# An FFN with earlier and chunked first tiles, a later sum of the softmax, and a later copy of the down weights

**Profiler page.** The page is one execution under the profiler, slowest core; times in us unless marked ns, Lnnn a source line. Parts: engine busy times, 40 slices in busy tenths (PEclk is TensorE's granted clock), DMA queues, the critical chain, the costliest instruction groups (busy, mean ns, idle before and its releaser), DMA issues. The chain is left out here.

```text
span 4029.1 us, 61264 instructions
## 1 busy us (share of the span) xinstructions
PE 3757.5 (93%) x22658; PEld 1726.6 (43%) x22853; DVE 3034.4 (75%) x4931; ACT 1711.7 (42%) x3085; POOL 2231.5 (55%) x1419
## 2 busy tenths in 40 slices
PE   3599999999999999999999999999999999999999
PEld 2243454334543445343444335433454344534344
DVE  9877787677866688667877778767786668866787
ACT  2166423653246622555226542356323552255522
POOL 1288523984258832687228852398425883268722
PEclk9699999999999999999999999999999999999999
DMA  4211101011011110101101110101101111011110
GB/s 164 79 35 33 53 22 36 17 42 47 24 30 29 36 45 19 40 26 33 48 24 36 33 53 19 38 17 41 48 24 31 29 36 45 19 38 27 33 48 22
DMA packets 106593, 152.83 MB, mean 38 GB/s; under 512 B 28176, under 2 KB 55568, under 8 KB 106128
## 3 DMA queue, kind: packets, MB, share of 16 engines
q1 hardware_dynamic: 106256, 148.49, 11.9%
HBM read 76.28 MB, written 19.66 MB: 24 GB/s over the span
## 5 line engine op out<-in xcount | busy, mean ns | idle before, releaser
L570 DVE TENSOR_REDUCE mx<-R 128x1 f32<-128x512 f32 x2080 | 1332.1, 685 | 567.3 <-PE R L662 561.0
L1191 ACT ACTIVATE arena<-SC 128x512 f32<-128x512 f32 x1344 | 747.8, 603 | 337.7 <-PE SC L1437 335.7
L1508 PE MATMUL SC<-wgu,split 128*128 128x512 f16 (+1 forms) x3456 | 715.9, 361 | 11.3 <-DVE split L1335 11.3
L1090 POOL TENSOR_TENSOR wd<-wd,arena 128x1024 f32<-128x1024 f32 x208 | 485.8, 2359 | 23.7 <-ACT arena L1191 22.6
L1116 POOL TENSOR_TENSOR arena<-arena,sc_h 128x704 f32<-128x704 bf16 (+2 forms) x136 | 176.1, 1312 | 577.0 <-DVE arena L495 577.0
L1508 PEld LDWEIGHTS SC<-wgu,split 128*128 128x128 f16 x3456 | 337.4, 98 | 345.6 <-DVE split L1335 13.2
L1191 ACT ACTIVATE wd<-SC 128x512 f32<-128x512 f32 x704 | 401.4, 604 | 195.9 <-PE SC L1437 185.6
L662 PE MATMUL R<-ks_even,qs_even 96*128 96x512 bf16 x1056 | 400.8, 395 | 57.1 <-issue 43.0
L1232 ACT ACTIVATE arena<-SC,gain 128x512 f32<-128x512 f32 (+1 forms) x192 | 125.0, 651 | 769.6 <-PE R L1508 396.2
L642 PE MATMUL R<-xT,wqkv 128*128 128x512 bf16 x1501 | 395.4, 381 | 28.9 <-DVE xT L557 14.8
L662 PE MATMUL R<-arena 96*128 96x512 bf16 x1024 | 373.8, 381 | 14.6 <-DVE xT L557 8.8
(11 more groups left out here) (138 smaller groups left out, 5332.1 us busy)
## 6 DMA issues: line engine op xcount, KB each, us to landing
x<-n_L_attn_embeddings_dram SPq DMA_DIRECT2D x136, 256.0 KB, 2.8
wd<-wd_kept SPq DMA_DIRECT2D x32, 512.0 KB, 5.1
out_dram<-x SPq DMA_DIRECT2D x64, 256.0 KB, 2.0
ks_even<-split SPq DMA_DIRECT2D x204, 64.0 KB, 2.0
qs_even<-split SPq DMA_DIRECT2D x408, 32.0 KB, 1.8
arena<-split SPq DMA_DIRECT2D x192, 64.0 KB, 2.0
arena<-split SPq DMA_DIRECT2D x384, 32.0 KB, 1.8
wd<-wd_kept SPq DMA_DIRECT2D x16, 384.0 KB, 6.9
```

The lines of the kernel that those rows point to most:

```text
L570: nc.vector.reduce_max(mx[:, j:j + 1], ring_of(ring, job)[:, :], AX_X).then_inc(max_done, 1)
L1090: nc.gpsimd.tensor_tensor(acc[u % 2][i], first, probs_of(s)[:, hs, :], ALU.add).then_inc(pool_sum, 1)
L1191: nc.scalar.activation(probs_of(s)[:, hd, :], SC[e % SLOTS][:, :], ACT.Exp, scale=SCALE).then_inc(exp_done, 1)
L1508: last = nc.tensor.matmul(GU[kk % 2][which][:, 0:w], xhT[i % 2][:, part_x * KH + k, :], wgu[:, part_w * KH + k, which * I + first:which * ...
```

**Timings so far.**

| what | value |
|---|---|
| time, median of 3 runs | 4034.84 us (4033.22 to 4035.09) |
| the profiled execution's own time | 4030.72 us |
| its span | 4029.1 us |
| TensorE matmul busy | 3757.5 us (93%) |
| VectorE busy | 3034.4 us (75%) |
| GpSimd busy | 2231.5 us (55%) |
| ScalarE busy | 1711.7 us (42%) |
| stretch 0 to 200 us (prologue), TensorE busy in its five 40 us | 5.42, 11.87, 24.51, 19.20, 24.71 us |
| stretch 0 to 200 us (prologue), VectorE busy in its five 40 us | 37.18, 38.48, 38.38, 32.10, 31.66 us |
| stretch 200 to 676 us, TensorE busy, granted clock | 457.37 us, 1.00 |

**Computes.**

```python
def _layernorm(x, axis=-1, eps=1e-05):
    ...
def _L0_attn_ref(embeddings, w_qkv):          # 16 heads of 32
    result = (embeddings @ w_qkv).reshape(b, s, 3, NUM_HEADS, HEAD)
    q, k, v = ...                              # (b, heads, s, 32) each
    scores = jnp.einsum('bnqd,bnkd->bnqk', q, k) / jnp.sqrt(jnp.float32(h))
    probs = jax.nn.softmax(scores, axis=-1)
    ctx = jnp.einsum('bnqk,bnkd->bnqd', probs, v)
    return jnp.transpose(ctx, (0, 2, 1, 3)).reshape(b, s, h)

def fp4_quant_dequant(x):                      # blocks of 16 along the last dim
    scale = jnp.maximum(jnp.max(jnp.abs(xb), axis=-1, keepdims=True) / 6.0, 1e-12)
    q = _GRID[jnp.searchsorted(_MID, jnp.abs(xb / scale))] * jnp.sign(xb / scale) * scale
def fp4_linear(x, w):
    return jnp.einsum('bsk,nk->bsn', fp4_quant_dequant(x), fp4_quant_dequant(w))
def _L0_ffn_ref(x, w_gate, w_up, w_down):
    h = jax.nn.silu(fp4_linear(x, w_gate)) * fp4_linear(x, w_up)
    return fp4_linear(h, w_down)

x = L0_attn_embeddings                         # (8, 1024, 512) f32
x = _layernorm(x + _L0_attn_ref(x, L0_attn_w_qkv))
x = _layernorm(x + _L0_ffn_ref(x, L0_ffn_w_gate, L0_ffn_w_up, L0_ffn_w_down))
```

**Modification.**

- Attention: "sum" goes from step 1 to step 2 and stands right in front of that step's weigh; sumT and ctx go from steps 2 and 3 to steps 3 and 4; the addition of a unit's context to x follows one tile later on GpSimd (after tile 4, in the last unit 3).
- Between attention and FFN: the first two quarters of the last projection stand in front of the last two weighs; x_turn(0) comes right behind the last sum.
- FFN, tile 0: row tile 1 is quantised and scaled before the last context, and transposed two chunks earlier; h of tile 0 is quantised, scaled and counted by chunks (as that of the last tile was), with x's low half of tile 1 in between. The moments of tile 2 come earlier.
- Prologue: the copy of the down weights to device memory is issued behind all loads of weights and no longer among them.

```diff
@@ -91,8 +91,8 @@
         ((3, (2, 3, 4)), (2, 2, 2, 1, 1, 1, 2, 1)), ((3, (5,)), (4, (0,)), (4, 0, 0, 0, 0, 1, 1, 2)),
         ((4, (1, 2, 3)), (0, 2, 2, 2, 2, 2, 2, 0)), ((4, (4,)), (1, 1, 1, 1, 0, 0, 0, 0)))
 SCORES_AT, VALUES_AT = (0, 1, 3, 4), 2
-SUM_STEP, SUM_T_STEP, CTX_STEP = 1, 2, 3
-ADD_TILE, ADD_TILE_LAST = 3, 2
+SUM_STEP, SUM_T_STEP, CTX_STEP = 2, 3, 4
+ADD_TILE, ADD_TILE_LAST = 4, 3
 LN_MOMENTS, LN_SCALE = 5, 6
 X_TURNS = [(UNITS - 3, t) for t in range(1, TILES)] + [(UNITS - 2, 0)]
 
@@ -117,21 +117,21 @@
     q = made[sum(by_step[:t]):sum(by_step[:t + 1])]
     other = []
     if u > 0:
-        other += [("sum", u - 1, 0)] if t == SUM_STEP else []
         other += [("sumT", u - 1, 0)] if t == SUM_T_STEP else []
         other += [("ctx", u - 1, 0)] if t == CTX_STEP else []
     if (u, t) in X_TURNS:
         other += [("xT", X_TURNS.index((u, t)), 0)]
+    total = [("sum", u - 1, 0)] if u > 0 and t == SUM_STEP else []
     neg = [("neg", u + 1, 0)] if t == TILES - 1 and not ends else []
     if t == 0:
         return m[0:1] + q[0:1] + m[1:2], m[2:3], [], m[3:4] + q[1:2], other, m[4:5] + q[2:] + m[5:]
-    return [], m[0:1] + q[0:1], m[1:2], neg + m[2:3] + other, m[3:4] + q[1:2], m[4:5] + q[2:] + m[5:]
+    return [], m[0:1] + q[0:1], m[1:2] + total, neg + m[2:3] + other, m[3:4] + q[1:2], m[4:5] + q[2:] + m[5:]
 
 
 def first_jobs():
 
     v = quarters(GROUPS, PROJ_JOBS - 1)
-    return ([("sum", UNITS - 1, 0), ("neg", UNITS, 0)] + v[0:2] + [("xhT", 0, 0)] + v[2:] + [("sumT", UNITS - 1, 0)],
+    return (v[0:2], [("sum", UNITS - 1, 0), ("xhT", 0, 0), ("neg", UNITS, 0)] + v[2:] + [("sumT", UNITS - 1, 0)],
             [("ctx", UNITS - 1, 0)])
 
 
@@ -139,7 +139,7 @@
 
 
     if i == 0:
-        return [], [], [("xhT", 1, 0)], []
+        return [("xhT", 1, 0)], [], [], []
     turns = [("hT", i - 1, n) for n in range(len(CHUNKS))]
     if i == TILES - 1:
         return turns[0:1], turns[1:2], turns[2:], [("hT", i, 0)]
@@ -349,12 +349,21 @@
         def pieces(i):
 
 
-            cols = H_PIECES if i < TILES - 1 else [chunk_cols(c) for c in range(len(CHUNKS))]
-            return [(len(H_PIECES) * i + n, c) for n, c in enumerate(cols)]
+            cols = [chunk_cols(c) for c in range(len(CHUNKS))] if in_chunks(i) else H_PIECES
+            before = len(H_PIECES) * i + (len(CHUNKS) - len(H_PIECES) if i > 0 else 0)
+            return [(before + n, c) for n, c in enumerate(cols)]
 
         def pieces_before(i, col):
 
-            return len(H_PIECES) * i + sum(c.start < col for _, c in pieces(i))
+            return pieces(i)[0][0] + sum(c.start < col for _, c in pieces(i))
+
+        def in_chunks(i):
+
+            return i in (0, TILES - 1)
+
+        def rounds_before(i):
+
+            return i + (len(CHUNKS) - 1 if i > 0 else 0)
 
         def chunk_cols(c):
             return slice(CHUNKS[c][0], CHUNKS[c][0] + CHUNKS[c][1])
@@ -800,8 +809,8 @@
                     if n == load_number[("round", DOWN_ROUNDS + 6)]:
                         for name in STACKS:
                             stack(GROUPS, name)
-                        sp.wait_ge(wT_done, 2 * DOWN_ROUNDS)
-                        sp.dma_start(wd_kept, wd[:, :, :]).then_inc(wd_saved, 16)
+                sp.wait_ge(wT_done, 2 * DOWN_ROUNDS)
+                sp.dma_start(wd_kept, wd[:, :, :]).then_inc(wd_saved, 16)
                 stack_maxima(UNITS)
                 stacks_done(sp, 1)
                 sp.wait_ge(m_loaded, 32)
@@ -1109,7 +1118,7 @@
                     def scale_h(i, n):
 
                         k, cols = pieces(i)[n]
-                        pool.wait_ge(rh_done, i + 1 + (n if i == TILES - 1 else 0))
+                        pool.wait_ge(rh_done, rounds_before(i) + 1 + (n if in_chunks(i) else 0))
                         if i >= 1:
                             pool.wait_ge(ring_full, ring.full(("hT", i - 1, (cols.stop - 1) // BANK)))
                         c = slice(cols.start // BLK, cols.stop // BLK)
@@ -1126,13 +1135,15 @@
                                 add(u - 1)
                     scale_x(0)
                     inverse_deviation("x", 1)
+                    inverse_deviation("x", 2)
+                    scale_x(1)
                     add(UNITS - 1)
                     for i in range(TILES):
-                        if i + 1 < TILES:
+                        if 1 <= i < TILES - 1:
                             scale_x(i + 1)
                         if 2 <= i < TILES - 1:
                             inverse_deviation("out", i - 2)
-                        if i + 2 < TILES:
+                        if 1 <= i < TILES - 2:
                             inverse_deviation("x", i + 2)
                         for n in range(len(pieces(i))):
                             scale_h(i, n)
@@ -1355,7 +1366,7 @@
                         first, w = CHUNKS[c]
                         dve.wait_ge(silu_done, k + 1)
                         if i >= 1 and c == 0:
-                            dve.wait_ge(rh_done, i)
+                            dve.wait_ge(rh_done, rounds_before(i))
                         nc.vector.scalar_tensor_tensor(h[:, first:first + w], GU[k % 2][1][:, 0:w], un_gain,
                                                        sg[:, k % 2, 0:w], ALU.mult, ALU.mult).then_inc(h_done, 1)
 
@@ -1367,26 +1378,31 @@
                         dve.wait_ge(y_added, i + 1)
                         moments("out", i, x1[:, i % 4, :], o_done)
 
+                    low_x(0)
                     maxima_transposed(UNITS)
-                    low_x(0)
                     reciprocals(UNITS - 1)
+                    first_moments(2)
+                    quantise_x(1)
                     context_out(UNITS - 1)
-                    for i in range(TILES - 1):
+                    for c in range(len(CHUNKS)):
+                        gated(0, c)
+                        if c == 1:
+                            low_x(1)
+                        dve.wait_ge(h_done, c + 1)
+                        quantise_h(0, chunk_cols(c))
+                    for i in range(1, TILES - 1):
                         gated(i, 0)
                         quantise_x(i + 1)
                         gated(i, 1)
-                        if i == 0:
-                            low_x(1)
-                        else:
+                        if i >= 1:
                             low_h(i - 1, 0)
                             if i >= 2:
                                 add_ffn(i - 2)
                                 second_moments(i - 2)
                             low_h(i - 1, 1)
                         gated(i, 2)
-                        if i >= 1:
-                            low_x(i + 1)
-                            low_h(i - 1, 2)
+                        low_x(i + 1)
+                        low_h(i - 1, 2)
                         if i + 2 < TILES:
                             if i == 2:
                                 dve.wait_ge(added, UNITS)
@@ -1489,6 +1505,7 @@
                                 weigh(s - 1)
                             if n in SCORES_AT:
                                 scores(u, t, SCORES_AT.index(n))
+                    run(first_jobs()[0])
                     weigh(len(steps) - 2)
                     weigh(len(steps) - 1)
 
@@ -1532,12 +1549,12 @@
                         if c == len(CHUNKS) - 1:
                             last.then_inc(y_done, 1)
 
-                    run(first_jobs()[0])
+                    run(first_jobs()[1])
                     for i in range(TILES):
                         places = tile_jobs(i)
                         gate_up(i, 0, 0)
                         if i == 0:
-                            run(first_jobs()[1])
+                            run(first_jobs()[2])
                         gate_up(i, 0, 1)
                         gate_up(i, 1, 0)
                         gate_up(i, 1, 1)
```

**Predicted.** The prediction took TensorE, busy 93% of the span, as the loop's limit and VectorE as the prologue's. It summed 44 + 3.6 + 5 - 11 = 41.6 us, so 4034.8 becomes about 3993 us, between 3980 and 4018.

**Effect.** Run time went down by 1.7%.

The kernel after takes 3966.11 us (median of 4 runs, 3960.91 to 3970.69) against 4034.53 us before: a ratio of 0.983, 95% interval 0.9813 to 0.9848.

What follows compares the result with a forecast made beforehand.

Steps and rivals of the forecast that it cites:

- The four waits at the handover: Attention to FFN, each pass: TensorE's waits of 1.55, 1.4, 1.4 and 1.2 us nearly all go, 44 us.
- The sum in front of the values: Attention: the later sum drops TensorE's wait for GpSimd's sums, winning 3.6 us.
- The price at the end of attention: Last context added later, delaying VectorE, GpSimd's last sums and last exponentials: 1.4 us a pass, 11 us lost.
- The prologue: Before the loop: VectorE's 6.5 us wait for a load queued behind the copy shrinks, about 5 us won.
- The way to the other side: Later sum holds back step 2's exponentials, 0.8 us in 56 units; attention's end costs double: about 4049 us; slower: 0.07.

**Why the prediction had the direction right and the size too small.**

Main cause: 41 of the 68 us come from the first two FFN tiles of each pass, because VectorE no longer delays TensorE there. From the first gate product to that of tile 2 a pass took 43.13 us before and takes 38.05 us after. With only the quantisation of h of tile 0 in one piece put back, the kernel took 3997.3 us instead of 3966.4, and this stretch 41.85 us: quantising h in chunks is worth 3.8 us a pass, and the 1.3 us left are the earlier row tile's, by difference.

The second cause is the attention part, and there the prediction failed: it was to lose 7 us (3.6 won, 11 lost) and won 13, which is 20 of the 28 us by which the profiled execution beat the forecast.

- **The four waits at the handover, 44 us forecast, all to vanish.** Right in mechanism and too small by about 7 us. All four vanished; the stretches around them (FFN tiles 0 and 1, and last score to first gate product) won 5.08 + 1.32 = 6.4 us a pass, 51 us in all. A wait as listed (5.5 us a pass) begins at the modelled end of the product before it; in a stream a float16 product starts 0.22 us after the last one, though it is shown as 0.38 us long, so each stall costs about 0.16 us more than the list says; that is 0.6 of the 0.9 us. The other 0.3 us are open.
- **The sum in front of the values, 3.6 us won by the vanished wait for GpSimd.** This is the step that failed. The wait did vanish, and was worth 4.1 us (2.89 us from the weight load ahead of that sum to the one behind it, where the other units' sums took 2.38, in 8 passes). But the larger effect was not in the forecast at all: the sum (a product with ones) and the weigh (the product with the values) are both blocks of float32 products on weights of 32 columns, and such a block between bfloat16 products costs 0.24 us at its edges. Joined, one pair of edges is saved, in 7 units of 8 passes: about 13 us. With only a score and a maximum product put between the two blocks, and everything as late as in the kernel after, the kernel was 18.7 us slower: 13 us of edges, the rest waits for banks and the low clock. The whole attention part was worth 13.4 us alone on the kernel before, and 12.3 us when taken out of the kernel after. The Trainium skill, page "TensorE: Matmul & The Clock Gate", section "Step-by-step: what each phase is for", says that the engine pulls weight loads ahead of running products where row groups don't conflict or the load goes to the background buffer. The trace agrees for the bfloat16 products inside a stream, whose loads start 0.22 us ahead of them, and shows the other case too: the first load of a float32 block starts with its product (both at 2684.08 in the kernel after), and so does that of the bfloat16 product behind the block (2687.65 and 2687.66). That this is what the edge is made of was only read from the rows; no run isolates it. Float32 alone doesn't bring the edge in every product: the float32 transposes start 0.22 us behind a bfloat16 product, and the next bfloat16 product 0.11 us behind the last of them, as they follow one another.
- **The price at the end of attention, 11 us charged** because the last context is added later and VectorE wants its moments. Over-sized: unit 7 became 0.44 us a pass longer, and as it also saved one edge of 0.24 us, the price was 0.68 us a pass, 5.4 us in all. The context's addition did fall behind GpSimd's sums of tile 3, but it began some 0.9 us sooner than assumed, mostly because GpSimd no longer idled 0.65 us for the context ahead of those sums. VectorE, busy with maxima, reached the moments only 0.19 us before the addition was done, where 1 to 1.5 us had been assumed; the moments started 0.6 us later than before. A maximum product's wait for VectorE, 0.9 us at its longest where it was 0.5, shows the rest.
- **The prologue, 5 us** for a load that queued behind the copy of the down weights. 6.1 us. Nearly the whole wait of 6.5 us for the load went to the end of the prologue; the copy, now issued at 136 us, is hidden. With the copy alone moved the kernel took 4027.35 us against 4034.25.
- **The way to the other side**, that the later sum holds back the exponentials of step 2 and TensorE waits 0.8 us in each unit, didn't come. The exponentials do start late: ScalarE idles 56 times until the sum is done, 128.4 + 48.1 = 176.5 us or 3.2 us each. But TensorE is in the sum itself for 1.7 us of that, the first two exponentials (1.09 us) run while it is in the weigh (1.8 us), and the scores' wait for exponentials is 3.3 us over the whole span, as before.

The stretches of the two profiled executions add up to 70 us (68 on the medians): handover and first FFN tiles 51, prologue 6, attention 13. These 13 are 13.4 us of edges and 4.1 us of the vanished wait, about 4 us from a shorter time at the low clock (an estimate, see below), less the 5.4 us at the end of attention and less some 3 us that are only the remainder. In unit 3 a pass even lost 0.26 us between first scores (33.78 to 34.04), though it too saved an edge. That remainder isn't settled: waits for the ring's PSUM banks moved rather than went, and no run separates them.

**What to carry to other kernels.**

Where a listed wait is short, size it by the distance of starts in a stretch that holds the same work, not by the wait alone; several stalls of 1.4 us were worth 0.16 us more each. Blocks of float32 products on weights of 32 columns cost something at their edges among bfloat16 products on full weights (0.24 us here), so put two such blocks together wherever a dependence allows, and count the edges before counting the waits. At the seam of two stages, cutting the first piece of work into the chunks in which its input arrives can be worth more than reordering it: 30 us against 10 here.

**What the runs showed of the hardware.**

After the gap between two passes (some 6 us in which TensorE runs nothing) the granted clock is at its lower level of 1.2 GHz for a while and then 2.4 GHz. How much of a pass's start falls into it differs from pass to pass, between 3.05 and 6.45 us in these traces, with a mean over 7 passes of 4.67 us before and 3.70 us after, 5.35 us in the kernel after with a score and a maximum product between the sum and the weigh, and 5.15 us in the kernel after with the attention part undone. TensorE's busy time and clock at the start of the seventh pass, after (us; busy us and instructions of TensorE, weight loads, VectorE, ScalarE, GpSimd; clock, DMA share, GB/s):

```profile
3017.00:3021.00 4.00, 2.01 (x14) 1.56 (x15) 0.69 (x1) 1.28 (x1) 2.43 (x1) 0.50 0.63 178
3021.00:3025.00 4.00, 4.00 (x26) 1.98 (x25) 3.25 (x6) 2.95 (x6) 1.07 (x1) 0.84 0.32 78
3025.00:3029.00 4.00, 4.00 (x33) 1.56 (x35) 3.61 (x6) 2.48 (x5) 3.54 (x2) 1.00 0.35 88
```

At half speed half of that time is lost where TensorE is the limit, so the 1.0 us between before and after is an estimated 0.5 us a pass, 4 us of the 16 that units 0 to 6 won. The passes themselves bear this out. In 14 passes of the kernel after (the second to eighth of two traces) units 0 to 6 grow by 0.53 us for each us at the low clock, and in 14 passes of the kernel before and of it with the copy alone moved by 0.47 us. With half of the low time taken off, units 0 to 6 take 234.1 us a pass before and 232.5 after. Why the time at the low clock differs from pass to pass and from trace to trace is open. The runs of the kernel after differ by up to 10 us; whether that comes from the low clock was not tested.

With the same estimate taken off, the kernel with the two blocks apart is 2.59 - 0.82 = 1.77 us a pass slower than the kernel after in units 0 to 6. These hold 6 of the 7 separated blocks of a pass, and 6 edges of 0.24 us make 1.44 us; the 0.3 us left are put down to waits. The seventh block lies in unit 7, which the low clock doesn't reach, and cost 0.23 us there.
